# Splitting the B rows beside the tiles, with other engines for the gate stores and the reversed copies

## The diff under test

The B chunks are split one per part, inside the tile loop: ScalarE makes the leading and the middle part between the tiles, GpSimd does both subtractions (the second writes the last part as bf16 directly), and SyncE issues each chunk's stores between tile stores and the part's delta store. The gate stores are issued by SyncE instead of ScalarE. The reversed copies are made by VectorE instead of ScalarE.

```diff
@@ -309,7 +309,7 @@
         u_full=count("u_full",TILES); u_taken=count("u_taken",TILES)
         norm=count("norm",CHUNKS+5+CHUNKS); std_ready=count("std_ready",1)
         conv=count("conv",3*TAPS); silus=count("silus",3); turned=count("turned",2)
-        b_lead=count("b_lead",CHUNKS); b_rest=count("b_rest",CHUNKS); b_mid=count("b_mid",CHUNKS); b_last=count("b_last",2*CHUNKS)
+        b_lead=count("b_lead",CHUNKS); b_rest=count("b_rest",CHUNKS); b_mid=count("b_mid",CHUNKS); b_last=count("b_last",CHUNKS)
         b_out=[count(f"b_out{n}",CHUNKS//2*3,16) for n in range(2)]; c_out=count("c_out",2,16)
         v_steps=count("v_steps",PARTS*5); e_ready=count("e_ready",PARTS); l_ready=count("l_ready",PARTS)
         delta_out=[count(f"delta_out{n}",PARTS,16) for n in range(2)]
@@ -330,16 +330,18 @@
         @block.sync
         def _(sp):
             for dst,name in loads: sp.dma_start(dst,d[name]).then_inc(w_ld,16)
-            for c in (x_in,*b_out,c_out,*delta_out,*dp_out,*skip_out): c.credit(sp)
+            for c in (x_in,*b_out,c_out,*delta_out,*dp_out,*skip_out,*gate_out): c.credit(sp)
             bterm=d["bterm"].rearrange("(x b) n l -> b n x l",b=BATCH)
             cmat=d["cmat"].rearrange("(n h b) l -> h b n l",h=2,b=BATCH)
             delta_d=d["delta"].rearrange("(h b) x -> h b x",h=2)
             drive_d=d["drive"].rearrange("(g b) x -> g b x",b=BATCH)
             x_in.inc(sp.dma_start(xn[:,:], d["x_t"][0]))
             def store_image(b,last):
-                for k in range(CHUNKS):
-
-                    wait(sp,b_last,b,2*(k+1))
+                for k in range(TILES//2):
+                    wait(sp,mm_taken,b,GT+k+1)
+                    gate_out[k%2].inc(sp.dma_start(d["gate"][b,2*k*TILE:(2*k+2)*TILE].rearrange("(j t) f -> t j f",t=TILE), gate[:,k%2,:,:]))
+                def store_b(k):
+                    wait(sp,b_last,b,k+1)
                     row=0
                     for i,terms in enumerate((3,2,1)):
                         n=2*terms
@@ -362,6 +364,7 @@
                 for q in range(PARTS+1):
 
                     for j in range(max(0,(q-1)*PART_TILES-LAG),q*PART_TILES-LAG): store_tile(j)
+                    if q: store_b(q-1)
                     if q<PARTS:
                         wait(sp,v_steps,b,5*q+5)
                         for h in range(2):
@@ -374,16 +377,29 @@
         @block.gpsimd
         def _(pool):
             pool.memset(padded[:,:,:],0.0).then_inc(borders,1)
-            res.credit(pool)
+            for c in (res,b_rest,b_last): c.credit(pool)
             with pool.Fori(0,BATCH) as b:
+                def b_residue(k):
+                    wait(pool,res,b,res.n); wait(pool,b_last,b,k); wait(pool,b_lead,b,k+1)
+                    b_rest.inc(pool.tensor_tensor(bres[B_ROW:B_ROW+16,k%2,:],xd[B_ROW:B_ROW+16,k*CHUNK:(k+1)*CHUNK],bpart[B_ROW:B_ROW+16,k%2,0,:],ALU.subtract))
+                    wait(pool,b_rest,b,k+1)
+                def b_finish(k):
+                    wait(pool,res,b,res.n); wait(pool,b_mid,b,k+1)
+                    b_last.inc(pool.tensor_tensor(bpart[B_ROW:B_ROW+16,k%2,2,:],bres[B_ROW:B_ROW+16,k%2,:],bpart[B_ROW:B_ROW+16,k%2,1,:],ALU.subtract))
+                    wait(pool,b_last,b,k+1)
+                b_residue(0)
                 for j in range(TILES):
 
                     wait(pool,hi,b,j+1)
                     res.inc(pool.tensor_tensor(du[:,j%R,:],du[:,j%R,:],dp[:,j%R,0,:],ALU.subtract))
+                    if j%PART_TILES==PART_TILES-1:
+                        b_finish(j//PART_TILES)
+                        if j+1<TILES: b_residue(j//PART_TILES+1)
+                for c in (res,b_rest,b_last): c.done()
 
         @block.scalar
         def _(act):
-            for c in (mm_taken,std_ready,silus,turned,e_ready,l_ready,hi,mid,b_lead,b_mid,gate_ready,*gate_out): c.credit(act)
+            for c in (mm_taken,std_ready,silus,e_ready,l_ready,hi,mid,b_lead,b_mid,gate_ready): c.credit(act)
             act.wait_ge(w_ld,16*len(loads)); act.wait_ge(borders,1)
             with act.Fori(0,BATCH) as b:
 
@@ -399,9 +415,6 @@
                     wait(act,mm_full,b,GT+k+1)
                     wait(act,gate_out[k%2],b,k//2)
                     mm_taken.inc(act.activation(gate[:,k%2,:,:],mm[(GT+k)%2][:,:].rearrange("p (j f) -> p j f",j=2),ACT.Silu))
-                    wait(act,mm_taken,b,GT+k+1)
-                    gate_out[k%2].inc(act.dma_start(d["gate"][b,2*k*TILE:(2*k+2)*TILE].rearrange("(j t) f -> t j f",t=TILE), gate[:,k%2,:,:]))
-
                 wait(act,u_full,b-1,TILES)
                 for k in range(PE_CHUNKS):
                     wait(act,mm_full,b,CV+k+1)
@@ -411,11 +424,7 @@
                     x=xa[:,h,r*(TOK//2):(r+1)*(TOK//2)]
                     silus.inc(act.activation(x,x,ACT.Silu))
                 silu_rows(0,0,2*TAPS-1); silu_rows(0,1,2*TAPS)
-                wait(act,silus,b,2)
-                turned.inc(act.activation(xr[:,0,:],xa[:,0,::-1],ACT.Copy))
                 silu_rows(1,1,3*TAPS)
-                wait(act,silus,b,3); wait(act,mm_taken,b,CV+PE_CHUNKS)
-                turned.inc(act.activation(xr[:,1,:],xa[:,1,::-1],ACT.Copy))
                 def b_middle(k):
                     wait(act,b_rest,b,k+1)
                     b_mid.inc(act.activation(bpart[B_ROW:B_ROW+16,k%2,1,:],bres[B_ROW:B_ROW+16,k%2,:],ACT.Copy))
@@ -424,11 +433,9 @@
                 for k in range(CHUNKS):
                     wait(act,mm_full,b,XD+k+1)
                     mm_taken.inc(act.activation(xd[:,k*CHUNK:(k+1)*CHUNK],mm[(XD+k)%2][0:XD_ROWS,:],ACT.Copy))
-
+                def b_first(k):
                     wait(act,mm_taken,b,XD+k+1); wait(act,b_out[k%2],b,3*(k//2))
                     b_lead.inc(act.activation(bpart[B_ROW:B_ROW+16,k%2,0,:],xd[B_ROW:B_ROW+16,k*CHUNK:(k+1)*CHUNK],ACT.Copy))
-                    if k: b_middle(k-1)
-                b_middle(CHUNKS-1)
                 def lead(j):
 
                     wait(act,u_taken,b,j+1)
@@ -451,11 +458,13 @@
                         l_ready.inc(act.activation(ln[:,:],ln[:,:],ACT.Ln))
                     if q:
                         for j in range((q-1)*PART_TILES+2,q*PART_TILES): parts(j)
+                        b_middle(q-1)
+                    if q<PARTS: b_first(q)
                 middle(TILES-1)
 
         @block.vector
         def _(dve):
-            for c in (norm,dl_taken,conv,b_rest,b_last,v_steps,u_taken,dp_ready,skip_ready): c.credit(dve)
+            for c in (norm,dl_taken,conv,turned,v_steps,u_taken,dp_ready,skip_ready): c.credit(dve)
             dve.wait_ge(w_ld,16*len(loads))
             for t in range(TAPS):
                 dve.tensor_scalar(tapdiag[:,t,:],ident[:,:],conv_w[:,1,t:t+1],None,ALU.mult).then_inc(setup,1)
@@ -495,17 +504,10 @@
                 for t in range(TAPS):
                     for r in range(2): tap(0,r,t,2*t+r-1)
                 for t in range(TAPS): tap(1,1,t,2*TAPS+t)
-                def b_finish(k):
-
-                    rest=bres[B_ROW:B_ROW+16,k%2,:]
-                    wait(dve,b_mid,b,k+1)
-                    b_last.link(dve,b,dve.tensor_tensor(rest,rest,bpart[B_ROW:B_ROW+16,k%2,1,:],ALU.subtract))
-                    b_last.inc(dve.tensor_copy(bpart[B_ROW:B_ROW+16,k%2,2,:],rest))
-                for k in range(CHUNKS):
-                    wait(dve,b_lead,b,k+1); wait(dve,b_last,b,2*(k-1))
-                    b_rest.inc(dve.tensor_tensor(bres[B_ROW:B_ROW+16,k%2,:],xd[B_ROW:B_ROW+16,k*CHUNK:(k+1)*CHUNK],bpart[B_ROW:B_ROW+16,k%2,0,:],ALU.subtract))
-                    if k: b_finish(k-1)
-                b_finish(CHUNKS-1)
+                wait(dve,silus,b,2)
+                turned.inc(dve.tensor_copy(xr[:,0,:],xa[:,0,::-1]))
+                wait(dve,silus,b,3); wait(dve,mm_taken,b,CV+PE_CHUNKS)
+                turned.inc(dve.tensor_copy(xr[:,1,:],xa[:,1,::-1]))
                 def take_tile(j):
                     n=j%R
                     u=up[j%2][:,:].rearrange("p (h k e) -> p h k e",h=2,k=DIRS)
@@ -549,7 +551,7 @@
                         v_steps.link(dve,b,dve.scalar_tensor_tensor(out=ln[:,:],in0=flat,scalar=0.0,in1=ln[:,:],op0=ALU.max,op1=ALU.add))
                         v_steps.link(dve,b,dve.tensor_tensor(flat,ln[:,:],ex[:,:],ALU.subtract))
                 for j in range(TILES-LAG,TILES): last_part(j)
-                for c in (norm,dl_taken,conv,b_rest,b_last,v_steps,u_taken,dp_ready,skip_ready): c.done()
+                for c in (norm,dl_taken,conv,turned,v_steps,u_taken,dp_ready,skip_ready): c.done()
 
         @block.tensor
         def _(pe):
```

## The computation

```python
xz = x @ w_in
xc, z = jnp.split(xz, 2, axis=-1)
xc = conv3x3_depthwise(xc, conv_w) + conv_b
xa = silu(xc)
x_dbl = x_flat @ w_xproj                       # x_flat: xa, 4096 tokens x 256
dts, Bp, Cp = jnp.split(x_dbl, [DT_RANK, DT_RANK + D_STATE], axis=-1)
dts = dts @ w_dt
xs = jnp.stack([x_flat, x_t, jnp.flip(x_flat, 1), jnp.flip(x_t, 1)], axis=1)
delta = softplus(delta + delta_bias)           # in the scan: h = h*exp(delta*A) + (delta*u)*B
...
y = y * silu(z)                                # silu(z) is the "gate"
```

## Where the time went without the edit

| | |
|---|---|
| time, median of 3 runs | 7422.96 us (7421.13 to 7425.88) |
| profiled execution, its own time | 7420.09 us |
| span of the profile | 7418.3 us |
| busy share of the span | PE 83%, DVE 79%, ACT 63%, POOL 46% |
| mean granted TensorE clock | 0.891 of full speed |

### Profiler output for the unedited kernel

The page is one execution under the profiler, slowest core; times in us unless marked ns, Lnnn a source line. Parts: engine busy times, 40 slices in busy tenths (PEclk is TensorE's granted clock), DMA queues, the critical chain, the costliest instruction groups (busy, mean ns, idle before and its releaser), DMA issues. The chain is left out here.

```text
span 7418.3 us, 307134 instructions
## 1 busy us (share of the span) xinstructions
PE 6124.6 (83%) x108086; PEld 3407.8 (46%) x108086; DVE 5871.9 (79%) x17280; ACT 4709.6 (63%) x15714; POOL 3420.8 (46%) x2161
## 2 busy tenths in 40 slices
PE   6877878688888888888888888885559898898878
PEld 3433434355555555555555555554443333333444
DVE  6768677799999999999999999995646565666766
ACT  3544545699999999999999999992113333332000
POOL 0312213566666666666666666663442122223555
PEclk8576675799999999999999999997779999998887
DMA  2434434677777777777777777778970000000000
GB/s 77 166 102 149 117 112 149 161 147 149 148 148 148 148 147 149 147 148 147 149 148 148 148 147 148 147 148 209 260 196 12 15 13 14 18 11 24 26 27 26
DMA packets 708086, 869.76 MB, mean 117 GB/s; under 512 B 149648, under 2 KB 583712, under 8 KB 682528
## 3 DMA queue, kind: packets, MB, share of 16 engines
q1 hardware_dynamic: 690464, 850.66, 52.2%
q10 hardware_dynamic: 17408, 16.78, 0.6%
HBM read 615.58 MB, written 251.66 MB: 117 GB/s over the span
## 5 line engine op out<-in xcount | busy, mean ns | idle before, releaser
L204 DVE TENSOR_TENSOR ss_state<-ss_decay,ss_state 128x172 f32<-128x172 f32 (+1 forms) x12288 | 3340.9, 335 | 244.2 <-ACT ss_hcopy L165 146.9
L242 PE MATMUL ss_state<-ss_drive,ss_bdiag 128*32 128x172 bf16 (+1 forms) x49152 | 2991.2, 249 | 465.5 <-DVE ss_state L204 307.0
L165 ACT ACTIVATE ss_hcopy<-ss_state 128x172 f32<-128x172 f32 x12285 | 3138.4, 312 | 124.8 <-DVE ss_state L204 32.9
L242 PEld LDWEIGHTS ss_state<-ss_drive,ss_bdiag 128*32 128x32 bf16 x49152 | 1268.9, 93 | 1756.7 <-DVE ss_state L204 999.6
L230 PE MATMUL ss_y<-ss_hcopy,ss_cdiag 128*32 128x86 f32 (+1 forms) x49152 | 1978.3, 237 | 5.0 <-issue 5.0
L147 POOL TENSOR_TENSOR ss_decay<-ss_delta,ss_neg_a 128x1024 f32<-128x1024 f32 x512 | 1212.8, 2369 | 1294.3 <-DMA ss_delta<-scratch_delta 1033.2
L230 PEld LDWEIGHTS ss_y<-ss_hcopy,ss_cdiag 128*32 128x32 f32 x49152 | 1186.4, 108 | 26.8 <-issue 5.7
L132 POOL TENSOR_TENSOR ss_bdiag<-ss_bstream,ss_bmask 48x1024 bf16<-48x1024 bf16 x512 | 966.3, 1887 | 132.6 <-DMA ss_bstream<-scratch_bterm 84.3
L160 ACT ACTIVATE ss_decay<-ss_decay 128x256 f32<-128x256 f32 x2048 | 835.4, 408 | 15.9 <-POOL ss_decay L147 15.9
L382 POOL TENSOR_TENSOR pc_du<-pc_du,pc_dp 128x1024 f32<-128x1024 f32 x128 | 293.0, 2291 | 1026.6 <-ACT pc_dp L436 1026.6
L881 POOL TENSOR_TENSOR at_ev<-at_v,at_er 128x1024 f32<-128x1024 f32 x128 | 241.3, 1895 | 627.6 <-DVE at_er L937 309.4
(11 more groups left out here) (185 smaller groups left out, 6944.4 us busy)
## 6 DMA issues: line engine op xcount, KB each, us to landing
ss_delta<-scratch_delta SPq DMA_DIRECT2D x512, 512.0 KB, 8.2
scratch_drive<-pc_dp SPq DMA_DIRECT2D x128, 768.0 KB, 3.8
ss_drive<-scratch_drive SPq DMA_DIRECT2D x512, 192.0 KB
ss_drive<-scratch_drive SPq DMA_DIRECT2D x512, 128.0 KB
scratch_y<-ss_ysb SPq DMA_DIRECT2D x1024, 64.0 KB
ss_drive<-scratch_drive SPq DMA_DIRECT2D x512, 64.0 KB
md_ys<-scratch_y SPq DMA_DIRECT2D x128, 256.0 KB, 4.4
md_ys<-scratch_y SPq DMA_DIRECT2D x256, 128.0 KB, 4.0
```

The lines of the kernel that those rows point to most:

```text
L165: act.activation(flat(hcopy[:,c,(s-1)%HRING,:],c),flat(state[c][(s-1)%2],c),ACT.Copy).then_inc(copied[c],1)
L204: op=dve.tensor_tensor(split(state[c][s%2],c),a,split(state[c][(s-1)%2],c),ALU.mult)
L242: op=pe.matmul(split(state[c][s%2][rows,:],c),bdiag[:,q,t].rearrange("p n g -> p (n g)")[:,rows],of_chunk(drive[:,q,t*DIRS*DH:(t+1)*DIRS*D ...
```

## Forecast, written ahead of the run

The prediction took the serial wait for B stores to bound the B stage and the store rate the tile loop. Per image, 32 us won less 10.4 given back leaves 21.6, times four 86 us: 7336 us, range 7290 to 7382.

## Measured

Faster: a run takes 1.6% less time than it did.

The changed kernel takes 7303.4 us (median of 4 runs, 7299.21 to 7305.34) against 7422.05 us (median of 4 runs, the 3 of the table ahead and one more): ratio 0.9841, 95% interval 0.9824 to 0.9858, so 118.7 us less. The profiled execution took 7299.21 us; its span is 7297.4 us.

A forecast was written before the change was run, and what follows sets the result against it.

The forecast's parts named there:

- The wait for B stores bounds the stage in which the B parts are made: First phase, making the B parts: ScalarE waits for the store of two chunks earlier, 4.27 us in a chunk.
- ScalarE starts to copy the projection out of PSUM (the drain) at about 101 us: First phase, before the drain: without two reversed copies of 3.62 us, ScalarE drains from about 101 us instead of 108.
- The tiles begin near 118 us: Start of the tile loop: near 118 us instead of 150.33, so 32 us earlier per image.
- two chunks were to be ready when the drain began: Projection: TensorE has two chunks in the banks when the drain begins and needs six more, 16 us.
- The gate stores give nothing: Gate steps: moving the store issue wins nothing; ScalarE waits for the landing of the store before last, whoever issues it.
- The tile loop is at the limit of its stores: Tile loop: 186 to 187 GB/s read as a store limit, so eight B chunks, 1.57 MB, cost 8.4 us per image.
- The sum of 10.4 us an image: Tile loop: what is given back per image, the B bytes' 8.4 us and 2 us for SyncE's wait.
- SyncE's wait for B ahead of the delta store costs 2 us an image: Tile loop: SyncE waits for B ahead of the delta store, allowed 2 us more per image.
- The way to a slower kernel that the forecast feared: Tile loop: SyncE behind GpSimd delays each part's stores 5 us, 40 us against 32, about 7455 us; slower 0.04.
- GpSimd's and ScalarE's added work fits their idle time: Tile loop: the B work added on GpSimd and ScalarE fits into their idle time.

## Afterwards

### Why the prediction was right in its direction and its main cause, and wrong on the store rate

The kernel took 7303.4 us where 7336 (7290 to 7382) was forecast. The main cause of the gain is that the splitting of the B rows no longer stands, chunk after chunk, between the projection and the first tile, each chunk waiting for the landing of an earlier store in one of two buffers. With nothing changed but four buffers instead of two, the kernel took 7333.06 us against 7416.81, and its first phase (the one that the diff touches) ended 90.8 us earlier, where the whole change wins 110.5 us; ScalarE's waits for B stores fell from 99.6 us over the phase to 5.2. With the B split moved into the tile loop alone, 75.0 us were won there, and with the reversed copies moved to VectorE alone 27.0 us; the two add up to 102 of 110.5. Four buffers together with the moved copies, which would leave the loop without B work, were not run.

- **The wait for B stores bounds the stage in which the B parts are made.** Right, as the four buffers show.
- **ScalarE starts to copy the projection out of PSUM (the drain) at about 101 us once the reversed copies are gone, and the copies fit into VectorE's idle time.** Right: 102.19 us, and VectorE makes a copy in 2.29 us where ScalarE took 3.62, from 100.28 us on, with 10.55 us idle before its next work. Putting copies and gate stores back on ScalarE together cost 35.6 us in the first phase, 8.9 us an image.
- **The tiles begin near 118 us.** The mechanism was right and one term too large: TensorE's last six chunks were priced at 7.95 us for three, 16 us. They went at 1.72 us each, 10.3 us, and the tiles began at 115.33 us; over the four images the start moved by 36.8 us on average, not 32. TensorE was busy for all of those 7.95 us, but it had waited 6.24 us before them, and its granted clock was 0.50 in the first chunk, which took 3.50 us, and 1.00 in the last, which took 1.88 (0.67 over the three; its two levels are 1.2 and 2.4 GHz). After the change it works without a gap and is granted 0.99 from 102 us on. A duration taken right behind a wait, at the lower clock, was not the duration of the same work without the wait. Another miss hid part of this one: two chunks were to be ready when the drain began, but the second was drained only at 103.97 us, after a wait of 1.19 us for TensorE.
- **The gate stores give nothing.** Right: the last gate step begins 51.6 to 52.6 us after the image's start in both kernels, since ScalarE waits for the landing of the store before last. The Trainium skill, in "DMA: Bandwidth & Descriptors", section "Issuing engines are not separate DMA queues", says that stores run on the same 16 DMA engines whichever engine issues them, and that another issuer saves only issue time; the trace agrees, with 53.5 us of ScalarE's waits for gate stores before and 58.0 after.
- **The tile loop is at the limit of its stores, 186 to 187 GB/s, so B costs its bytes, 8.4 us an image.** This step failed. Stores of B's size added to the loop of the kernel before, from buffers that were ready, raised its rate from 188 to 197 GB/s over five parts of four tiles and cost nothing: 7423.81 us against 7422.08. That the sum of 10.4 us an image came near the measured 9.05 (36.2 over four) was chance.
- **SyncE's wait for B ahead of the delta store costs 2 us an image.** Too small: with the delta store put ahead of B, the loops were 14.1 us shorter in all, 3.5 us an image. In the part looked at, SyncE comes to B's stores first, waits there for GpSimd, and keeps delta back by 6 us (complete at 145.2, issued at 151.1); and B, delta and a tile's store then go out together. Doubling B's stores in that burst cost 14 to 17 us an image, while the same bytes at a better time were free. The way to a slower kernel that the forecast feared, stores held by 5 us a part at a cost of 5 us each, had the hold right and its price not: a part grew by 1.2 us, from 22.3 to 23.5.
- **GpSimd's and ScalarE's added work fits their idle time.** ScalarE's fits: its two B copies stand right ahead of the exponential of each part, and it still waits for VectorE before all 32 of these, 34.4 us in all where it was 64.8. GpSimd's is not settled. With the delta store put ahead of B, the loops are still 22.1 us longer in all than before. Either B still lands in front of the tile's store, or GpSimd's added work slows VectorE, which is busy 161.4 us in the first image's loop instead of 156.0: the subtractions that make each tile's last part take 222.3 us over the phase instead of 203.9, and 204.0 with B's stores added to the old loop but no B work on GpSimd. Whether this lengthens the loop, no run shows.

The time lay in the predicted range, 33 us below its middle. The sum of the forecast was a gain of 86 us; the first phase gave 110.5, 19 us of the difference from the start of the tiles (147.2 us against 128), 5 from the loops (36.2 against 41.6). The other 8 us of the 118.7 lie in phases whose code is the same and whose time moved by 20 us among the kernels of this study, so they are not put down to the change.

### What to carry to other kernels

A rate that a loop shows in two places is not yet a limit: ask which wait sets the moment at which the stores go out, and test it by adding bytes at a moment when the queue is free. When work moves beside a loop, look at where its store stands in the issuing engine's order: a store that waits for a late result holds up the ready ones behind it, and the burst that follows is paid by whoever needs the last of them. When a serial stage of store, wait and refill shows an idle machine, more buffers are the quick test of the cause, and may win most of the time alone, here 90.8 of 110.5 us.

### What the runs showed of the hardware that was not expected

GpSimd's second subtraction (16 x 512) took 2.02 us beside VectorE's softplus instruction, and 1.14 us in the last part, where VectorE stood idle for most of it; VectorE's subtraction beside GpSimd's next work took 2.12 us where it takes 1.21 with GpSimd idle:

```profile
138.30 1.21 DVE L525 TENSOR_TENSOR pc_dp<-pc_du,pc_dp 128x1024 bf16<-128x1024 f32 x1
...
146.83 1.50 DVE L542 SCALAR_TENSOR_TENSOR pc_ex<-pc_delta 128x1024 f32<-128x1024 f32 x1
147.33 2.02 POOL L388 TENSOR_TENSOR pc_bpart<-pc_bres,pc_bpart 16x512 bf16<-16x512 f32 x1
149.72 2.12 DVE L525 TENSOR_TENSOR pc_dp<-pc_du,pc_dp 128x1024 bf16<-128x1024 f32 x1
...
286.07 2.31 POOL L394 TENSOR_TENSOR pc_du<-pc_du,pc_dp 128x1024 f32<-128x1024 f32 x1 [3.19 <-ACT pc_dp L443]
288.46 1.14 POOL L388 TENSOR_TENSOR pc_bpart<-pc_bres,pc_bpart 16x512 bf16<-16x512 f32 x1
```

The Trainium skill, in "SBUF — State Buffer", section "Who interferes with whom", says that a VectorE instruction with two inputs in SBUF contends with a GpSimd instruction that reads SBUF; the trace agrees, with 2.02 against 1.14 us for the same GpSimd instruction.

TensorE was granted 0.50 of full speed, its lower level, in five parts of the tile loop, while it was busy for 106.35 of 111.45 us before the change and for 107.61 of 117.62 us after it.
